# Attention and mixture of experts: the value of an expert through ScalarE and GpSimd

**Profile.** The page is one execution under the profiler, slowest core; times in us unless marked ns, Lnnn a source line. Parts: engine busy times, 40 slices in busy tenths (PEclk is TensorE's granted clock), DMA queues, the critical chain, the costliest instruction groups (busy, mean ns, idle before and its releaser), DMA issues.

```text
span 874.6 us, 15064 instructions
## 1 busy us (share of the span) xinstructions
PE 789.6 (90%) x5146; PEld 255.3 (29%) x5146; DVE 744.4 (85%) x1312; ACT 690.4 (79%) x1367; POOL 491.9 (56%) x490
## 2 busy tenths in 40 slices
PE   4697768799999999999999999999999999999987
PEld 2232112233232323232333232323232323233222
DVE  6697989698989898989898999898989898989921
ACT  2893757588888888888888888888888878888885
POOL 7832002826686657566757584766676667462431
PEclk9898889899999999999999999999999999999999
DMA  9981632542847455462829273454637284741222
GB/s 247 267 199 42 160 118 67 173 73 53 172 77 166 68 149 86 125 106 64 176 36 200 37 181 59 121 112 120 117 77 165 54 172 76 166 67 31 33 41 37
DMA packets 93582, 98.20 MB, mean 112 GB/s; under 512 B 16005, under 2 KB 82566, under 8 KB 90358
## 3 DMA queue, kind: packets, MB, share of 16 engines
q1 hardware_dynamic: 74322, 84.91, 39.2%
q0 software_dynamic: 19184, 12.33, 11.4%
HBM read 53.49 MB, written 46.86 MB: 115 GB/s over the span
## 4 chain that ended last, share of the span: by engine, by line
PE 69%; DVE 17%; ACT 7%; issue 3%; DMA 2%; SPq 1%; ACTq 0%
PE psum L587 23%; PE psum L558 18%; DVE mx L919 12%; PE psum L575 7%; PE psum L521 7%; PE psum L682 4%; ACT probsT L833 4%; PE psum L539 2%; DVE xT L1006 2%; PE psum L616 2%; PE psum L500 2%; ACT xT L816 1%; DMA q_stack<-cmax 1%; ACT oT L786 1%; DVE xt L1010 1%
## 5 line engine op out<-in xcount | busy, mean ns | idle before, releaser
L919 DVE TENSOR_REDUCE mx<-psum 128x1 f32<-128x512 f32 x1024 | 645.9, 681 | 73.5 <-PE psum L558 65.7
L833 ACT ACTIVATE probsT<-psum 128x512 f32<-128x512 f32 x1024 | 570.2, 601 | 147.4 <-PE psum L575 143.1
L558 PE MATMUL psum<-k_stack,q_stack 48*128 48x512 bf16 x1024 | 329.0, 389 | 30.3 <-DVE mx L919 23.8
L575 PE MATMUL psum<-q_stack,k_stack 50*128 50x512 bf16 x1024 | 323.3, 388 | 9.7 <-DVE late L867 3.7
L587 PE MATMUL psum<-probsT,v_ones 128*32 128x512 f32 x2048 | 276.6, 612 | 10.9 <-ACT oT L786 7.3
L558 PEld LDWEIGHTS psum<-k_stack,q_stack 48*128 48x128 bf16 x1024 | 70.0, 94 | 355.0 <-DVE mx L919 322.7
L1155 POOL DMA_INDIRECT lg<-xn_rows,idx_all x64 | 63.4, 991 | 92.1 <-DVE w_all L970 75.2
L1172 POOL DMA_INDIRECT out_dram<-xt,idx_all x64 | 101.1, 1580 | 19.3 <-issue 14.6
L575 PEld LDWEIGHTS psum<-q_stack,k_stack 50*128 50x128 bf16 x1024 | 67.0, 94 | 24.5 <-ACT probsT L833 14.8
L587 PEld LDWEIGHTS psum<-probsT,v_ones 128*32 128x32 f32 x2048 | 41.9, 108 | 97.9 <-issue 53.1
L521 PE MATMUL psum<-e_split,w_split 128*128 128x512 f32 x192 | 62.4, 433 | 7.6 <-issue 5.6
(11 more groups left out here) (122 smaller groups left out, 622.6 us busy)
## 6 DMA issues: line engine op xcount, KB each, us to landing
stack_dram<-split SPq DMA_DIRECT2D x32, 384.0 KB, 4.5
q_stack<-stack_dram SPq DMA_DIRECT2D x30, 384.0 KB, 6.7
k_stack<-stack_dram SPq DMA_DIRECT2D x30, 384.0 KB, 8.2
stack_dram<-split SPq DMA_DIRECT2D x32, 256.0 KB, 3.7
o_dram<-oT SPq DMA_DIRECT2D x240, 18.0 KB
stack_dram<-split SPq DMA_DIRECT2D x32, 128.0 KB, 4.2
out_dram<-in_L_attn_x_dram SPq DMA_DIRECT2D x16, 256.0 KB, 3.4
w<-in_L_ffn_w_dram SPq DMA_DIRECT2D x32, 128.0 KB
```

The source lines that it names most:

```text
L558: nc.tensor.matmul(psum[:, SM[n % 3], :], q_stack[rows, b % SLOTS, a, m * P:(m + 1) * P], k_stack[rows, b % SLOTS, a, :], start=True, stop ...
L575: nc.tensor.matmul(psum[:, ST[m % 3], :], k_stack[rows, b % SLOTS, a, i * P:(i + 1) * P], q_stack[rows, b % SLOTS, a, :], start=True, stop ...
L833: nc.scalar.activation(probsT[:, 4 * (step % 3) + j, :], psum[:, ST[m % 3], :], ACT.Exp, scale=SCALE).then_inc(exp_done, 1)
L919: nc.vector.tensor_reduce(mx[:, chunk % 2, at:at + 1], psum[:, SM[n % 3], :], AX_X, ALU.max).then_inc(max_done, 1)
```

**Starting point.**

- device time, median of 3 (range): 874.88 us (871.86 to 878.07)
- the profiled execution, its span: 876.38 us, 874.6 us
- mean granted TensorE clock: 0.976
- busy: PE, DVE, ACT, POOL: 789.6, 744.4, 690.4, 491.9 us (90, 85, 79, 56%)
- chain that ended last, by engine: PE 69%, DVE 17%, ACT 7%, issue 3%, DMA 2%
- in it, some lines: mx L919 12%; probsT L833 4%; gated L1006 2%; tanh L816 1%; value's product L1010 1%
- DVE mx L919: 1024 of 681 ns
- ACT probsT L833: 1024 of 601 ns

**Reference program.**

```python
# x: (16, 512, 128); 16 heads of 8; 16 experts, DFF 256, 32 tokens an expert and row
x = L0_attn_x
xn = _layernorm(x)
attention = softmax(rope(q) @ rope(k).T / sqrt(8)) @ v @ Wout + bout     # of xn
# experts, of xn
tokens, weights = top_k(softmax(silu(xn @ router_w1) @ router_w2), 32)
gate = silu(expert_inputs @ w1)
value = expert_inputs @ w2
expert_out = (gate * value) @ w3
return x + attention + scatter_add(tokens, expert_out * weights)
```

**Change tried.** ScalarE copies the value out of PSUM, times 0.5, into a tile of its own, `value` (row 2 of xT, free by then), and frees the bank. GpSimd multiplies it with `gated` into hT. A new count, `h_made`, goes up with each of these products. ScalarE waits for it before it overwrites `value`, VectorE before it overwrites `gated`, and TensorE before y0 and y1. On GpSimd the product stands ahead of `cut_w` of the next expert.

```diff
+        value = xT[:, 2]
+        h_made = sem("h_made")
@@ TensorE
                 elif name[0] == "y":
+                    pe.wait_ge(h_made, 2 * b + 2)
                     start_task(no)
@@ ScalarE
+                elif name[:-1] == "value":
+                    act.wait_ge(misc_done, no + 1)
+                    if b == 0 and name[-1] == "0":
+                        act.wait_ge(misc_done, TASK_NO["v", 2] + 1)
+                    after(act, h_made, 2 * b + int(name[-1]))
+                    nc.scalar.mul(value, misc, 0.5).then_inc(misc_free, 1)
@@ VectorE
                 elif name[0] == "g":
                     dve.wait_ge(th_made, 2 * b + int(name[-1]) + 1)
+                    after(dve, h_made, 2 * b + int(name[-1]))
                     nc.vector.scalar_tensor_tensor(gated, th, 1.0, misc, ALU.add, ALU.mult
                                                    ).then_inc(misc_free, 1)
-                elif name[:-1] == "value":
-                    dve.wait_ge(misc_done, no + 1)
-                    nc.vector.scalar_tensor_tensor(hT[:, int(name[-1]), :], misc, 0.5, gated, ALU.mult,
-                                                   ALU.mult).then_inc(misc_free, 1)
@@ GpSimd
+            def hidden_product(e, f):
+                pool.wait_ge(misc_free, TASK_NO[f"value{f}", e] + 1)
+                if f == 0:
+                    after(pool, misc_done, TASK_NO["y1", e - 1] + 1 if e > 0 else 0)
+                nc.gpsimd.tensor_tensor(hT[:, f, :], value, gated, ALU.mult).then_inc(h_made, 1)
-                elif name == "value1" and no + 1 < E:
-                    cut_w(no + 1)
+                elif name is not None and name[:-1] == "value":
+                    hidden_product(no, int(name[-1]))
+                    if name == "value1" and no + 1 < E:
+                        cut_w(no + 1)
```

**Outcome.** New time over old: 1.008, so slower.

The changed kernel took 882.62 us (median, 880.8 to 883.41), the kernel before 874.88 us (median, 871.86 to 878.07). The ratio is 1.008, with a 95% interval of 1.0061 to 1.0098. The profiled execution took 882.18 us, its span is 880.4 us, its mean granted clock 0.971.

What follows compares the result with a forecast made beforehand. TensorE (69% of the chain of waits) and VectorE (17%) were taken to share the limit. 874.9 - 5.9 (VectorE) + 1.8 (ScalarE) + 1.0 (GpSimd) = 871.8 us; predicted 872 us, range 862 to 884 us.

Steps and rivals of the forecast that it cites:

- the price of the waits for GpSimd: GpSimd's 32 added products: results wanted mostly one or two steps later, most on time; 1 us lost for late ones.
- the gain less ScalarE's price: Value products off VectorE's path, 13 x 0.45 = 5.9 us gained; perhaps 3 of 32 copies landing on ScalarE, 1.8 us lost.
- A rival, that ScalarE's copies delay the exponentials: Posed with the experiments: 32 copies of 0.6 us on ScalarE make the loss; two-tile kernel about 882 us; no chance given.
- how long a product waits on GpSimd: On GpSimd, busy 56% of the span: a stall of 2.81 us for a transfer with 1.27 us of work behind it.
- The strongest way to the other side: VectorE and TensorE wait in order for GpSimd: 8 x 4.08 = 33 us, 11 us if two thirds hide; 883 us.
- the 1 us of the prediction: Loss counted for GpSimd products caught behind a transfer and so late for the next gate or y0.

**Why the prediction was wrong.**

**Wrong: the direction, and the step that failed was the price of the waits for GpSimd.** The prediction was 872 us against 874.9 before; the kernel took 882.6 us, within the range but on the other side. It said of GpSimd's products that their result is wanted one or two steps later, "so most are on time", and counted 1 us for the rest. Most were on time, but a few were not, and those cost about 12 us. It also gave VectorE's gate as one that wants the result; what the gate waits for is that GpSimd has finished reading the tile which the gate overwrites.

**The main cause of the slowdown is one wait: VectorE may not write gate1's product into the single `gated` tile before GpSimd has multiplied value0 with what lies in it, and GpSimd, which works through its list in order, comes to that late.** Five gates waited 11.3 us in all, the longest two 5.38 and 1.97 us, and the row maxima stand behind the gate in VectorE's list, and TensorE behind the maxima. With a second `gated` and a second `value` tile, the work on every engine unchanged, the kernel took 870.6 us, 12.0 us less and 0.6% below the kernel before (ratio 0.9942, interval 0.9923 to 0.9961), and no gate waited for GpSimd, though GpSimd's products were still late (at expert 8, with the longest wait, by 4.9 us behind ScalarE's copy, and 6.2 us with one tile). With value1 alone moved, whose product has no gate close behind, it took 872.4 us; with value0 alone moved, the same amount of work, 880.2 us.

**Right: the gain less ScalarE's price, as one sum.** The prediction counted 5.9 us gained from the 32 products that leave VectorE and 1.8 us lost on ScalarE's copies, 4.1 us net. The kernel with two tiles, which has the same work without the waits, is 5.1 us faster than the one before by the medians taken together (870.6 against 875.7). In the stretches of the changed kernel without a large wait, 4.6 us were gained. The two terms were not measured apart. The busy times that they start from were about 30% too high (21.7 us off VectorE and 19.2 us onto ScalarE, measured 15.3 and 13.6), as the records of neighbouring instructions overlap. A rival, that ScalarE's copies delay the exponentials and so make the loss, would have left the two-tile kernel at 882 us, and falls.

**Mis-sized: how long a product waits on GpSimd.** The prediction took the 2.81 us of one wait for a transfer, and the mean load of 56%, as the measure. The lateness comes from stretches in which GpSimd has no pause of more than about 0.3 us and then stands for a transfer. Ahead of the longest wait it worked for 24 us, from 504.50 to 528.67 us, among this four gathers of about 1 us each and four scatters of 1.6 us, 12 us with their gaps, and then came the addition of the attention, which waits for those scatters to land. At expert 8 the copy of value0 was done at 527.97 us and its product began at 534.12. The Trainium skill, in "TensorE: Matmul & The Clock Gate", section "Architectural detail: the array is 16× 32×32, not 1× 128×128", has VectorE and ScalarE as strictly first in, first out, and GpSimd so for each of its cores; the trace agrees, as both GpSimd's product and VectorE's maxima stood behind what waited, 3.03 and 5.38 us. When the addition that waits was put three steps later, with a single tile for the gate and one for the value, the waits of the experts 7 and 8 vanished, one at expert 13 grew from 0.55 to 4.06 us, and the kernel still took 880.3 us. So no single wait ahead of the product is the whole of it: what is missing is slack between the product and the gate that overwrites its input.

**Not sized: what comes after a wait.** The waits at the experts 7 and 8 are 7.35 us, of which 0.46 each would have gone to the tanh in any case, but the 24 steps around them took 9.7 us more than before (82.34 against 72.67). Part of the difference is TensorE's clock. Windows of the changed kernel (us, busy us and count of PE, PEld, DVE, ACT, POOL, then granted clock, DMA share, GB/s), and under them those of the kernel before:

```profile
525.00:535.00 10.00, 6.57 (x46) 1.84 (x42) 5.03 (x8) 6.86 (x14) 6.46 (x6) 1.00 0.63 98
535.00:545.00 10.00, 7.60 (x36) 1.92 (x36) 6.46 (x11) 3.95 (x8) 1.49 (x2) 0.66 0.24 26
```

```profile
525.00:535.00 10.00, 8.97 (x62) 2.30 (x54) 9.40 (x17) 8.29 (x17) 4.77 (x5) 1.00 0.61 82
535.00:545.00 10.00, 9.87 (x66) 2.96 (x63) 9.04 (x15) 8.20 (x16) 3.72 (x4) 1.00 0.14 21
```

A shorter window of the changed kernel:

```profile
538.00:541.00 3.00, 3.00 (x16) 0.43 (x14) 1.74 (x3) 1.16 (x2) 0.00 (x0) 0.50 0.00 0
```

TensorE had no matmul to do for 5.7 us, until 537.40 us. From 535 to 545 us the granted clock was 0.66, a mix of its two levels, 1.2 and 2.4 GHz, and from 538 to 541 us it was 0.50, the lower one. The eight products with V at 538.54 took 1.93 us in place of 1.07, and the three matmuls of a task at 541.37 took 1.54 in place of 0.96. After the wait at expert 7, with 2.28 us without a matmul, the clock was 0.51 from 488 to 490 us. At the experts 1 and 12 it stayed at 1.00, after 1.46 and 1.02 us, and there the eight steps took 1.4 and 1.0 us more than those of the kernel with two tiles, just the waits of 1.94 and 1.50 us less the 0.50 us for the tanh.

**The strongest way to the other side was the right one.** The prediction named it, VectorE and TensorE waiting in order for GpSimd, at 883 us. It gave too little weight to it. That its figure meets the 882.6 us is partly luck: it reckoned with eight stalls of 4.08 us, two thirds of them hidden, and there were five waits, 11.3 us together, of which the two longest cost TensorE's clock besides. The question that it didn't put is how many steps lie between a value0 and its gate1, and how late GpSimd is there. All five waits are where the two are one or two steps apart and the product began 1.7 us or more behind its copy. In expert 6 they are neighbours too, but the product was only 1.0 us late; in expert 9 it was 5.9 us late, but the two are four steps apart; no gate waited in either. TensorE's y0, which wants the result itself, waited for GpSimd once, for 0.8 us, at expert 15. The eight steps around it took 0.9 us more in every kernel that moves value1, the two-tile kernel among them, and no more with value0 alone. For that kind of wait the 1 us of the prediction was right.

**What to carry to other kernels.**

A step moved to another engine brings two new waits: for its result, and for the tile that it still reads. The second is easily missed, as it falls on the engine that was to be relieved, and a second tile takes it away: here it turned 0.8% slower into 0.6% faster at no further work. To price such a wait, do not go by the mean load of the slow engine: look in its timeline, place by place, how far it is behind where the moved step would come, with its work and its waits for transfers counted, and compare that with the distance in the schedule to the one who waits.

**What the runs showed of the hardware beyond that.**

- A float32 product of two SBUF tiles of 128 x 512 takes GpSimd 1.27 us, VectorE's product from PSUM of the same size 0.68 us. The Trainium skill, in "GPSIMD Engine Reference", section "3.1 Elementwise — side-by-side cycle accounting", has about 2.6 cycles of 1.2 GHz for an element of a two-input operation, 1.11 us for 512 by an estimate from it; the trace agrees in the main, its 1.27 us being 0.16 us longer.
- 32 such products on GpSimd left the maxima at 682 ns (681 before) and the exponentials at 601 ns (601 before). Of the 1024 maxima the longest took 694 ns in both kernels, so none took longer beside a product.
- The wait of one engine can cost more than its length. One wait of 5.38 us at a gate made the eight steps around it 7.0 us longer (31.61 us against 24.59 before, taken between two runs of an operation that comes every eight steps), the lower clock afterwards included. Waits of 1.94 and 1.50 us, after which the clock stayed at 1.00, cost no more than their length.
